# Transposes in 64-row tiles, phases of two chunks, and the shortest rows clipped by ScalarE

## What was changed

Each 128 x 128 transpose becomes two of 64 input rows, one for each half of the array's rows; the two halves go to different PSUM banks. Two chunks (8 blocks) are transposed in one go, then the outputs of the pair of chunks before them follow, with score slots ahead of each of the two; scores are always made in four strips of 32. A bank now holds one half of the queries of a pair of chunks, and ScalarE still takes two exponentials of 128 x 512 per pair. ScalarE copies the output sums out in the phase in which the last output ran, ahead of its other work, and for q = 0 it does the clip (Relu) and the subtraction (Identity with a bias, after one negation of four maxima), each in an instruction of its own, in place of VectorE's single one. Scores run up to 92 blocks ahead.

```diff
-NPROB = 12
+NPAIR = 6
+HALF = P // 2
...
-        probs = [sb(f"probs{i}", [P, CHUNK]) for i in range(NPROB)]
+        less_top = sb("less_top", [P, 2, QUAD])
+        probs = [sb(f"probs{i}", [P, 2, CHUNK]) for i in range(NPAIR)]
...
+        ACT_QUADS = (0,)
+        by_act = [n for n, (u, q, r) in enumerate(tiles) if q in ACT_QUADS]
+        clipped_at = {n: i + 1 for i, n in enumerate(by_act)}
...
+        for n in by_act:
+            u, q, r = tiles[n]
+            c = first_chunk[u] + (1, 13)[q] + 2 * r
+            relu_after[c] = n
+            less_after[c + 2] = n
...
-        BATCH, LAG_P, LAG_E, LAG_F = 8, 2, 1, 4
-        LEAD, T_SHARE = 84, 0.625
+        BATCH, LAG_P, LAG_E, LAG_F = 2, 2, 0, 4
+        LEAD = 92
...
+        boundary = lambda c: min(x for x in batch_after if x >= min(c, NC - 1))
...
-                evac_after.setdefault(min(c + LAG_E, NC - 1), []).append((u, half))
-            fold_after.setdefault(min(c + LAG_F, NC - 1), []).append(u)
+                evac_after.setdefault(min((c + LAG_E) | 1, NC - 1), []).append((u, half))
+            fold_after.setdefault(boundary(c + LAG_F), []).append(u)
...
-            slots_after[c] = next_slots(c, QUAD * (T_SHARE * (c + 1) + (1 - T_SHARE) * outputs))
             for k in batch_after.get(c, ()):
+                slots_between[k] = next_slots(c, QUAD * outputs)
                 outputs += 1
-                if k % 2 and k != batch_after[c][-1]:
-                    slots_between[k] = next_slots(c, QUAD * (T_SHARE * (c + 1) + (1 - T_SHARE) * outputs))
...
-            ring.append(("chunk", c))
+            if c % 2:
+                ring += [("half", (c // 2, h)) for h in range(2)]
...
-            def exponent(c):
-                if c >= NPROB:
-                    act_e.wait_ge(pv_done, c - NPROB + 1)
-                read("chunk", c, probs[c % NPROB][:], bank_of("chunk", c), ACT.Exp, SM_SCALE)
+            def exponent(j, h):
+                if j >= NPAIR:
+                    act_e.wait_ge(pv_done, 2 * (j - NPAIR) + 2)
+                read("half", (j, h), probs[j % NPAIR][:, h, :], bank_of("half", (j, h)), ACT.Exp, SM_SCALE)
+
+            def negate(n):
+                s = slot_of[n]
+                act_e.wait_ge(scaled, s + QUAD)
+                nc.scalar.activation(less_top[:, (clipped_at[n] - 1) // QUAD % 2, :], top[:, s % NTOP:s % NTOP + QUAD], ACT.Copy, scale=-1.0).then_inc(negated, 1)
+
+            def relu(n):
+                u, q, r = tiles[n]
+                row = rows[q][:, r, 0:(QUAD * q + r + 1) * P]
+                act_e.wait_ge(scaled, slot_of[n] + 1)
+                nc.scalar.activation(row, row, ACT.Relu).then_inc(relu_done, 1)
+
+            def less_max(n):
+                u, q, r = tiles[n]
+                i = clipped_at[n] - 1
+                row = rows[q][:, r, 0:(QUAD * q + r + 1) * P]
+                act_e.wait_ge(negated, i // QUAD + 1)
+                act_e.wait_ge(relu_done, i + 1)
+                nc.scalar.activation(row, row, ACT.Identity, bias=less_top[:, i // QUAD % 2, r:r + 1]).then_inc(clipped, 1)
...
-            for c in range(NC):
-                exponent(c)
+            for c in range(1, NC, 2):
+                for h in range(2):
+                    exponent(c // 2, h)
                 if c == NC - 1:
                     break
                 for u, half in evac_after.get(c, ()):
                     accumulated(u, half)
+                if c in less_after:
+                    less_max(less_after[c])
+                if c in relu_after:
+                    n = relu_after[c]
+                    if tiles[n][2] == 0:
+                        negate(n)
+                    relu(n)
...
             def less_max(s):
                 n, k0, kn = slots[s]
                 u, q, r = tiles[n]
+                if n in clipped_at:
+                    return
...
-            def scores(s, strips=1):
+            def scores(s):
...
-                    for a in range(0, P, w):
+                    for a in range(0, P, QW):
                         at = (QUAD * q + r) * P + a
-                        last = mm(ps[a:a + w, 2 * (s % 2) + i, 0:wd], qx[u % 2][:, at:at + w], kx[u % 2][:, k:k + wd], start=True, stop=True)
+                        last = mm(ps[a:a + QW, 2 * (s % 2) + i, 0:wd], qx[u % 2][:, at:at + QW], kx[u % 2][:, k:k + wd], start=True, stop=True)
...
-                wait_for_bank(pe, "chunk", c)
-                for q, r, k in blocks:
-                    at = strip(q, r) * P
-                    last = nc.tensor.transpose(bank_of("chunk", c)[:, at:at + P], rows[q][:, r, k * P:(k + 1) * P], ident[:])
-                last.then_inc(t_psum, 1)
+
+            def transposed(j):
+                for c in (2 * j, 2 * j + 1):
+                    wait_for_rows(c)
+                for h in range(2):
+                    wait_for_bank(pe, "half", (j, h))
+                last = {}
+                for c in (2 * j, 2 * j + 1):
+                    u, half, blocks = chunks[c]
+                    for q, r, k in blocks:
+                        at = (QUAD * (c % 2) + strip(q, r)) * HALF
+                        for h, own in enumerate((slice(0, HALF), slice(HALF, P))):
+                            last[h] = nc.tensor.transpose(bank_of("half", (j, h))[:, at:at + HALF], rows[q][own, r, k * P:(k + 1) * P], ident[own, own])
+                        if c % 2 and (q, r, k) == blocks[-1]:
+                            last[0].then_inc(t_psum, 1)
+                            last[1].then_inc(t_psum, 1)
...
-                    last = mm(ps[a * QW:(a + 1) * QW, ACC, q * P:(q + 1) * P], vx[u % 2][:, k, :], probs[c % NPROB][:, a * P:(a + 1) * P],
+                    last = mm(ps[a * QW:(a + 1) * QW, ACC, q * P:(q + 1) * P].rearrange("p (h c) -> p h c", h=2), vx[u % 2][:, k, :], probs_of(c, a),
...
             for c in range(NC):
-                transposed(c)
-                for s in slots_after[c]:
-                    scores(s)
+                if c % 2:
+                    transposed(c // 2)
                 for k in batch_after.get(c, ()):
+                    for s in slots_between[k]:
+                        scores(s)
                     output(k)
-                    for s in slots_between.get(k, ()):
-                        scores(s, strips=QUAD)
```

More of the change, by code:

```diff
@@ L591, in attention @@
         top = sb("row_max", [P, NTOP])
-        unused = sb("unused", [P, NTOP])
-        probs = [sb(f"probs{i}", [P, CHUNK]) for i in range(NPROB)]
+        less_top = sb("less_top", [P, 2, QUAD])
+        probs = [sb(f"probs{i}", [P, 2, CHUNK]) for i in range(NPAIR)]
         o_parts = [sb(f"o_parts{i}", [P, NQ, P]) for i in range(2)]
@@ L613, in attention @@
         t_psum, t_read = sem("t_psum"), sem("t_read")
+        negated, relu_done, clipped = sem("negated"), sem("relu_done"), sem("clipped")
         pv_done, o_done = sem("pv_done"), sem("o_done")
@@ L641, in attention @@
         ends_tile = lambda s: s + 1 == NS or slots[s + 1][0] != slots[s][0]
+        ACT_QUADS = (0,)
+        by_act = [n for n, (u, q, r) in enumerate(tiles) if q in ACT_QUADS]
+        clipped_at = {n: i + 1 for i, n in enumerate(by_act)}
+        row_done_at = {n: i + 1 for i, n in enumerate(n for n in range(len(tiles)) if n not in clipped_at)}
+        slot_of = {n: s for s, (n, k0, kn) in enumerate(slots)}
+        relu_after, less_after = {}, {}
+        for n in by_act:
[3 more added lines that the diff above has]
+            less_after[c + 2] = n
         key_blocks = [0]
@@ L668, in attention @@
                 for d in range(DT):
-                    ctx_after.setdefault(min(c + 3 + 8 * d, NC - 1), []).append((b, g, d))
+                    ctx_after.setdefault(boundary(c + 3 + 8 * d), []).append((b, g, d))
                 for half in range(2):
-                    proj_after.setdefault(min(c + 19 + 8 * half, NC - 1), []).append((b, g, half))
+                    proj_after.setdefault(boundary(c + 19 + 8 * half), []).append((b, g, half))
         made, made_at = 0, {}
@@ L679, in next_slots @@
             return range(first, made)
-        slots_first, slots_after, slots_between = next_slots(-1, 0), {}, {}
+        slots_first, slots_between = next_slots(-1, 0), {}
         outputs = 0
         for c in range(NC):
-            slots_after[c] = next_slots(c, QUAD * (T_SHARE * (c + 1) + (1 - T_SHARE) * outputs))
             for k in batch_after.get(c, ()):
+                slots_between[k] = next_slots(c, QUAD * outputs)
                 outputs += 1
-                if k % 2 and k != batch_after[c][-1]:
-                    slots_between[k] = next_slots(c, QUAD * (T_SHARE * (c + 1) + (1 - T_SHARE) * outputs))
             made_at[c] = made
@@ L793, in _ @@
                 diag = rows[q][:, r, t * P:(t + 1) * P]
-                pool.wait_ge(row_done, n + 1)
+                if n in clipped_at:
+                    pool.wait_ge(clipped, clipped_at[n])
+                else:
+                    pool.wait_ge(row_done, row_done_at[n])
```

(29 more changed lines are left out.)

## What the kernel has to compute

```python
scores = relu(einsum('bhqd,bhkd->bhqk', q, k)) * R_hat[None]      # R_hat depends on head and |i - j|
scores = where(causal, -inf, scores)                               # keys after the query are masked
attn = softmax(scores / sqrt(16), axis=-1)
ctx = einsum('bhqk,bhkd->bhqd', attn, val)
out = x + ctx.reshape(b, n, 256) @ Wo + bo + ffn(xn)               # all in float32
```

## The kernel as it stood

| what | value |
|---|---|
| time, median of 3 | 3846.93 us (3846.81 to 3847.51) |
| the profiled execution: time, span | 3848.17 us, 3846.4 us |
| TensorE busy over the span | 3742.8 us (97%) |
| VectorE busy | 2786.6 us (72%) |
| ScalarE busy | 1637.7 us (43%) |
| GpSimd busy | 843.2 us (22%) |
| mean granted TensorE clock | 0.996 |

### Its profile

The page is one execution under the profiler, slowest core; times in us unless marked ns, Lnnn a source line. Parts: engine busy times, 40 slices in busy tenths (PEclk is TensorE's granted clock), DMA queues, the critical chain, the costliest instruction groups (busy, mean ns, idle before and its releaser), DMA issues. The chain is left out here.

```text
span 3846.4 us, 91300 instructions
## 1 busy us (share of the span) xinstructions
PE 3742.8 (97%) x36049; PEld 2621.6 (68%) x36049; DVE 2786.6 (72%) x5593; ACT 1637.7 (43%) x3138; POOL 843.2 (22%) x1486
## 2 busy tenths in 40 slices
PE   7999999999999999989999999999999999999999
PEld 3555555555555555568887788888888888788887
DVE  4444444444444444189999999999999999999996
ACT  3222222222222222046555555555555556555554
POOL 1333333333333333311111111111111111111110
PEclk9999999999999999989999999999999999999999
DMA  3111110111101110232222222223222223222221
GB/s 103 33 33 33 33 33 27 33 33 33 33 27 33 33 33 21 56 107 66 66 67 63 63 60 79 78 75 97 59 72 78 72 74 93 59 73 79 78 75 39
DMA packets 111180, 221.30 MB, mean 58 GB/s; under 512 B 8160, under 2 KB 85472, under 8 KB 102624
## 3 DMA queue, kind: packets, MB, share of 16 engines
q1 hardware_dynamic: 110816, 216.19, 19.2%
HBM read 165.70 MB, written 50.47 MB: 56 GB/s over the span
## 5 line engine op out<-in xcount | busy, mean ns | idle before, releaser
L802 ACT ACTIVATE probs<-ps_attn 128x512 f32<-128x512 f32 x2176 | 1183.8, 599 | 891.0 <-PE ps_attn L941 880.6
L941 PE MATMUL ps_attn<-ident,rows 128*128 128x128 f32 x8704 | 1165.1, 275 | 0.5
L941 PEld LDWEIGHTS ps_attn<-ident,rows 128*128 128x128 f32 x8704 | 986.6, 141 | 174.1 <-issue 59.4
L872 DVE TENSOR_SCALAR rows<-rows,row_max 128x1664 f32<-128x1664 f32 (+15 forms) x1024 | 801.4, 783 | 0.0
L795 POOL TENSOR_SCALAR_AFFINE_SELECT rows<-rows 128x128 f32<-128x128 f32 x1024 | 299.9, 293 | 1838.0 <-DVE rows L872 1838.0
L441 DVE TENSOR_TENSOR act<-ps,silu_w 128x512 f32<-128x512 f32 x256 | 175.2, 689 | 641.8 <-POOL silu_w L238 641.8
L953 PE MATMUL ps_attn<-probs,vx 128*32 128x128 f32 x17408 | 596.0, 274 | 0.0
L238 POOL TENSOR_TENSOR silu_w<-silu,weightT 128x512 f32<-128x512 f32 x256 | 338.5, 1322 | 1068.0 <-ACT silu L312 1067.2
L953 PEld LDWEIGHTS ps_attn<-probs,vx 128*32 128x32 f32 x17408 | 467.4, 110 | 116.6 <-issue 70.0
L863 DVE CUSTOM_DVE_ANT_0 rows<-ps_attn,early 128x1024 f32<-128x1024 f32 (+7 forms) x512 | 504.7, 986 | 29.9 <-PE ps_attn L927 24.1
L863 DVE CUSTOM_DVE_ANT_0 rows<-ps_attn,factor 128x1024 f32<-128x1024 f32 (+7 forms) x512 | 504.4, 985 | 17.4 <-PE ps_attn L927 12.0
(11 more groups left out here) (105 smaller groups left out, 2981.0 us busy)
## 6 DMA issues: line engine op xcount, KB each, us to landing
early<-table SPq DMA_DIRECT2D x32, 1024.0 KB, 19.2
factor<-table SPq DMA_DIRECT2D x32, 1024.0 KB, 19.2
q_parts<-early SPq DMA_DIRECT2D x96, 128.0 KB
k_parts<-early SPq DMA_DIRECT2D x96, 128.0 KB
early<-q_parts SPq DMA_DIRECT2D x32, 384.0 KB
early<-k_parts SPq DMA_DIRECT2D x64, 192.0 KB
qx<-q_parts SPq DMA_DIRECT2D x32, 384.0 KB
kx<-k_parts SPq DMA_DIRECT2D x64, 192.0 KB
```

The source lines that it names most:

```text
L802: nc.scalar.activation(dst, src, func, scale=scale).then_inc(t_read, 1)
L872: nc.vector.tensor_scalar(row, row, 0.0, top[:, s % NTOP:s % NTOP + 1], ALU.max, ALU.subtract).then_inc(row_done, 1)
L941: last = nc.tensor.transpose(bank_of("chunk", c)[:, at:at + P], rows[q][:, r, k * P:(k + 1) * P], ident[:])
```

## Forecast, written ahead of the run

TensorE and VectorE were taken to bind the attention together, at about 32.5 us a unit after the change instead of 33.8; 1.3 us x 64 = 83 us less gave 3765 us, range 3710 to 3835.

## Measured

The edit cost 1.8% of the run time.

The changed kernel takes 3917.14 us (median of 4 runs, 3914.4 to 3924.47) beside 3847.15 us; the ratio is 1.0185, with a 95% interval of 1.0167 to 1.0203. That is 70 us more where 82 us less was forecast.

What follows compares the result with a forecast made beforehand.

Steps and rivals of the forecast that it cites:

- the way from two engines' work to the time of a unit: Attention: VectorE about 31.5 us and TensorE 32 to 32.5 us a unit, neither bounding alone, put a unit at about 32.5 us.
- VectorE's saving: Attention: four clips a unit leave VectorE, 4 x 383 ns = 1.53 us, perhaps 1.4 net of overlap, leaving about 31.5 us.
- That ScalarE has room for them: Attention: the clips go to ScalarE, which has over 40% to spare, and are due several chunks later.
- TensorE's terms: Attention: halved transposes save 6 to 7 us a unit, added tile-shape changes cost 5.1; net 1 to 2 us less.
- A transposed block: TensorE's transposes in the attention: two halves side by side take 60 to 70 ns a block instead of 112.
- a change of tile shape: TensorE between transposes and column strips: about 8.5 changes a unit become 34; 25.5 more at 0.2 us are 5.1 us.
- The way to the other side that the prediction named: TensorE's half transposes: loads not overlapping keep 112 ns a block, 326 us more, about 4170 us; slower overall had chance 0.14.

## Looking back

### Why the prediction failed

Forecast was 3765 us; the kernel takes 3917.14.

**The step that failed is the way from two engines' work to the time of a unit.** The prediction had VectorE with 31.5 us of work a unit and TensorE with 32 to 32.5, and put the unit at 32.5, as if the waits between the two would stay as small as they were (VectorE idled 0.9 us of each 33.7 us before). The work came out near or under that: VectorE works 2043.5 us / 64 = 31.9 us a unit, and TensorE's pairs of chunks, where nothing disturbs them, take 1.63 us in the median, 28 us for the 17 pairs of a unit (folding the output sums and the projections come on top). But the unit takes 34.8 us, because VectorE idles 2.85 us of it. **That is the main cause of the slower time: VectorE's idle time between its first and last score slot rose from 57.9 to 182.5 us, while its busy time fell by only 55.5.** Before, TensorE was busy for 97% and its list of small steps kept VectorE fed. In the changed order (8 blocks of transposes, then two chunks of outputs, score slots ahead of each of the two) both have slack, and they are tied by two score slots only: TensorE stands before a full slot while outputs and transposes behind it in its list could go, and later VectorE stands while the next scores are behind those outputs and 8 blocks of transposes. The largest single gap is at the turn from a unit's shortest rows to the next long ones: VectorE idles 1.14 us a unit there, 0.02 before.

Three parts of that were each changed alone:
- The place of the score slots. With one more place for them in every round of TensorE's list, ahead of the transposes, and the same instructions, the kernel took 3876.19 us, 41 us less. Half clock fell with it from 137 to 79 us, so a part of the 41 us may be the clock's.
- Late instructions. TensorE stalls for 54.7 us in all, each time 5.4 to 10.5 us after the issue of the 1024 KB load of the decay factor, and each stall ends 1.2 to 1.6 us after a 16 KB transfer of instructions has ended. With that load cut to 8 KB (the factor's values left stale) two of 32 stalls stayed, both behind a 2048 KB load, and the kernel took 3901.37 us, 16 us less. Before, with 259 instead of 376 transfers of instructions, the same load caused none.
- The clock. Past the start of the attention half clock (1.2 GHz) was granted for 137 us, and for none before the change. With products of constants that nothing reads put into TensorE's wait at the turn, 48 us of it were left and the kernel took 3901.9 us, 15 us less.

With all three the kernel took 3837.1 us, 80 us less than the changed kernel and under the 3847.15 of before. Together they are a little more than the loss of 70 us; that the kernel before would gain nothing from the small load, having no such stalls, is argued and was not run. They do not account for the rest of the way to 3765 us: VectorE still idles for 118 us there. That it is the same tie, two slots and rounds of two chunks, is argued from the trace (0.82 us a unit at the turn), and not shown by a run: none had more slots.

**VectorE's saving was over-sized.** Expected were 1.4 us a unit; the busy time fell by 55.5 us / 64 = 0.87. The sum took the records' durations and allowed 0.13 us for overlap. In the trace of before each clip's record overlaps the next instruction's by 0.08 us, which leaves 1.20 us a unit; and the reads of the row maximum that ran under the clips now take 31.4 us of their own in all instead of 15.4, 0.25 us a unit. Over all, a clip is worth 0.21 us where its record says 0.28 to 0.48. And even that brought no time: with the clips of the shortest rows given back to VectorE the kernel took 3910.94 us, no slower than with them on ScalarE, and VectorE's idle time was 58 us shorter. The clips had filled time in which VectorE waits without them. That ScalarE has room for them held in the mean only: once a unit TensorE then waited 0.40 us for an exponential, and never there with the clips given back.

**TensorE's terms were near, and on the safe side in their sum.** A transposed block takes 72 ns where 60 to 70 were estimated, against 112 before (58 ns from the start of one block to the next); a change of tile shape costs 0.20 us of idle weight loader into the transposes, as was assumed for both ways, but 0.07 out of them. The sum's 32 to 32.5 us started from the 33.8 us of the whole unit; TensorE was busy for 32.8 of them, so 1 to 2 us less make 31 to 32, and its busy time came to 2014 us / 64 = 31.5, half clock included. With whole transposes in the new order the kernel took 4071.27 us, so the row tiles (the halves of 64 rows) are worth 154 us there. The way to the other side that the prediction named, weight loads of the halves that do not overlap, did not happen; that the time could go wrong with every engine's work less was not among its rivals.

### What to carry to other kernels

When two engines that bound a kernel together both get faster, their sums no longer give the time: look at how much work the buffers between them hold (here two slots, 0.4 to 0.7 us each at the rows of 256 to 512 keys) and compare it with the longest stretch of other work that stands between two hand-overs in the producer's list (here two chunks of outputs and 8 blocks of transposes, 1.2 us). Before moving work off an engine, look at whether it fills a place where that engine would otherwise wait. A list with a third more instructions can run into late instructions while a large load is under way, and an engine that now waits can come back at half clock; both are to be looked for first in a trace whose engines all have less to do.

### What was not expected of the hardware

- Instructions of TensorE came up to 3.9 us late in the changed kernel, only while a 1024 KB load was in flight, with 376 transfers of instructions in the profiled execution; each of the 32 stalls ended 1.2 to 1.6 us after the end of such a transfer. With 259 transfers (before) and 309 (transposes whole) no gap of TensorE's matmuls over 0.3 us in the attention was marked issue.
- Waits of TensorE of 1.61 and 1.05 us close to each other were followed by half clock in the unit shown, and 16 half transposes took 1.12 us there instead of 0.71. Half clock stood at this place in 22 of 64 units; some units with two waits of about 1 us or more came through at full clock. Products without use in those waits made the kernel 15 us faster.
- Taking stalls away made the half clock longer (174 us after 137): TensorE, less held up by late instructions, waited 154 instead of 114 us for a free slot.
